# Banks, queue order and order of products at both ends of a fused attention kernel

**Profile.** How to read it: one execution, slowest core, us unless ns; L and a number is a source line. 1 busy time by engine, 2 the same in 40 slices (tenths; PEclk the granted TensorE clock), 3 DMA queues, 4 the chain that set the end, 5 groups by cost and what they waited for, 6 DMA issues and landing times.

```text
span 259.3 us, 7034 instructions
## 1 busy us (share of the span) xinstructions
PE 244.4 (94%) x2746; PEld 191.7 (74%) x2752; DVE 186.6 (72%) x474; ACT 146.4 (56%) x284; POOL 101.5 (39%) x139
## 2 busy tenths in 40 slices
PE   7979999999999999999999999999969889999984
PEld 7844467786687678777777778787758778888853
DVE  3586688676833686777887897856556879998995
ACT  1333454454445887665776667666707157877772
POOL 2161113342302568335662688365500023434430
PEclk9979799999999999999999999999979999999999
DMA  6999999970079001100110000000000000010001
GB/s 210 374 382 402 396 399 370 379 278 3 1 223 335 10 0 47 40 3 4 40 43 3 4 3 0 3 3 4 3 0 3 3 1 3 0 43 20 21 25 61
DMA packets 15378, 26.83 MB, mean 103 GB/s; under 512 B 1233, under 2 KB 8689, under 8 KB 15345
## 3 DMA queue, kind: packets, MB, share of 16 engines
q1 hardware_dynamic: 14848, 26.28, 28.3%
q10 hardware_dynamic: 496, 0.10, 0.2%
HBM read 25.33 MB, written 1.05 MB: 102 GB/s over the span
## 4 chain that ended last, share of the span: by engine, by line
PE 66%; DVE 17%; issue 5%; POOL 5%; ACT 3%; DMA 2%; SPq 0%; DVEq 0%; POOLq 0%; ACTq 0%
PE b L1331 11%; PE b L1092 7%; PE b L1373 7%; PE b L1093 6%; PE b L1094 6%; PE b L1350 5%; PE b L1254 3%; PE b L1206 3%; PE b L1250 3%; PE b L1257 3%; PE b L1172 2%; DVE yT_lo L964 2%; PE b L1503 2%; DMA xwq<-in_xWq 2%; DVE smk L910 2%
## 5 line engine op out<-in xcount | busy, mean ns | idle before, releaser
L593 ACT ACTIVATE phi<-b 128x512 f32<-128x512 f32 x48 | 26.0, 598 | 15.3 <-PE b L1331 15.3
L842 DVE TENSOR_TENSOR x_lo<-b,x_hi 128x512 fp32r<-128x512 f32 x32 | 21.7, 688 | 16.8 <-ACT x_hi L460 16.7
L343 POOL TENSOR_TENSOR lnr<-lnv,mh 128x1 f32<-128x1 f32 x16 | 8.8, 552 | 60.8 <-DVE lnv L709 60.8
L400 POOL TENSOR_TENSOR sq_lo<-sq_sum,sq_hi 128x512 fp32r<-128x512 f32 x16 | 20.6, 1287 | 25.9 <-ACT sq_hi L460 25.9
L518 ACT ACTIVATE sq<-b 128x512 f32<-128x512 f32 x32 | 19.3, 603 | 18.2 <-PE b L1094 18.2
L394 POOL TENSOR_TENSOR sq_sum<-sq,sq 128x512 f32<-128x512 f32 x16 | 20.7, 1293 | 21.7 <-ACT sq L518 21.7
L1092 PE MATMUL b<-nT_lo,wp_hi 128*128 128x512 f32 x64 | 26.8, 419 | 0.1
L1373 PEld LDWEIGHTS b<-va,smk 128*64 128x64 f32 x512 | 18.3, 142 | 11.3 <-issue 7.2
L1373 PE MATMUL b<-va,smk 128*64 128x65 f32 x512 | 21.8, 232 | 5.0 <-DVE y L932 2.8
L1093 PE MATMUL b<-nT_hi,wp_lo 128*128 128x512 f32 x64 | 25.1, 391 | 0.0
L1094 PE MATMUL b<-nT_hi,wp_hi 128*128 128x512 f32 x64 | 25.0, 391 | 0.0
(11 more groups left out here) (178 smaller groups left out, 628.6 us busy)
## 6 DMA issues: line engine op xcount, KB each, us to landing
cT<-in_ctxT SPq DMA_DIRECT2D x8, 1028.0 KB, 12.0
cn<-in_ctx SPq DMA_DIRECT2D x8, 1024.0 KB, 10.6
wv_raw<-in_aWv SPq DMA_DIRECT2D x1, 1024.0 KB, 14.2
wp_raw<-in_aWq SPq DMA_DIRECT2D x4, 256.0 KB, 4.8
wp_raw<-in_aWk SPq DMA_DIRECT2D x4, 256.0 KB, 5.0
w_raw<-in_w2T SPq DMA_DIRECT2D x1, 1024.0 KB, 5.7
wo<-in_aWo SPq DMA_DIRECT2D x1, 1024.0 KB, 8.3
w_raw<-in_w1T SPq DMA_DIRECT2D x1, 1024.0 KB, 5.1
```

The costliest lines, as they stand in the source:

```text
L400: nc.gpsimd.tensor_tensor(sq_lo[n % 2][:], sq_sum[:], sq_hi[n % 2][:].bitcast(F32), ALU.subtract).then_inc(sq_l, 1)
L593: nc.scalar.activation(phi(n, a)[:], feature_bank(a), ACT.Exp).then_inc(f_exp, 1)
L842: nc.vector.tensor_tensor(x_lo[n % 2][r][:], proj_bank(n, r), x_hi[n % 2][r][:].bitcast(F32), ALU.subtract).then_inc(x_l, 1)
```

**Timings so far.**

- time, median of 3 (lowest, highest): 260.74 us (260.09, 263.33)
- the profiled execution's own time, its span: 261.14 us, 259.3 us
- PE busy: 244.4 us (94%)
- DVE busy: 186.6 us (72%)
- ACT busy: 146.4 us (56%)
- POOL busy: 101.5 us (39%)
- mean granted TensorE clock: 0.979
- moved by DMA: 26.83 MB

**Reference program.**

```python
x = x + cross_attention(layernorm(x), ctx)   # 32 batches, 32 queries x 257 keys, width 256, one head
x = x + favor_attention(layernorm(x))        # 16 heads of 64, 128 exponential features, causal:
#   phi(a) = exp(a @ Wf - |a|^2/2) / sqrt(128)
#   y_t = sum_{s<=t} (phi(q_t).phi(k_s)) v_s / (sum_{s<=t} phi(q_t).phi(k_s) + 1e-6);  out = y @ Wo
x = x + ffn(layernorm(x))                    # ternary weights, 8-bit rounding of activations, 256 -> 1024 -> 256
```

**Modification.**

- `clc` is cleared by DVE, and a selecting matrix `spread` is built from the identity; `last_keys` is one 128x128 by 128x512 product in place of four with one row each. The four results come at other places and in other banks.
- xwq and bv are loaded by ACT's queue, the identity by SP's; cT(2) is issued ahead of wv_raw.
- PE computes v1 ahead of u and qk. DVE takes v1 and the bias of groups 0 and 1 ahead of the statistics of groups 2 and 3, and normalises those two behind the first softmax bias. xT(1) and qk(1) come later in the first group. `scores` waits for the two halves of qk apart.
- The statistics of groups 6 and 7, and avT of group 1, are moved on DVE. POOL splits xwv only after the first softmax bias.
- Numerator 23 goes to bank b1 instead of b7, and the waits of 24 and 26 change with it.
- `attention(15)` comes behind the two transposes of group 0, and DVE masks it ahead of outputs 28 to 31.

```diff
@@ -150,6 +150,7 @@
         xwv_hi = z.take("xwv_hi", [P, DC, D], F32R)
         xwv_lo = z.take("xwv_lo", [P, DC, D], F32R)
         av = z.take("av", [P, D])
+        spread = z.take("spread", [P, P])
         feat = z.take("feat", [P, 2, NF])
         ones = z.take("ones", [P, P])
         avT_hi = z.take("avT_hi", [P, DC, P], F32R)
@@ -178,7 +179,7 @@
         b4, b5, b6, b7 = b45[:, 0, :], b45[:, 1, :], b67[:, 0, :], b67[:, 1, :]
 
         def last_bank(j):
-            return (b2[:], b6)[j % 2]
+            return (b2[:], b0[:], b2[:], b6)[j]
 
         def qk_bank(j, m):
             return (b7, b6)[m][:, 0:D] if j < 2 else b7[:, m * D:(m + 1) * D]
@@ -196,7 +197,7 @@
             return {13: b0[:], 14: b2[:], 15: b4}.get(u, b6)
 
         def value_bank(v):
-            return {25: b6, 26: b1[:], 27: b0[:], 29: b3[:], 30: b5, 31: b6}.get(v, b7)[:, 0:HALF * VW]
+            return {23: b1[:], 25: b6, 26: b1[:], 27: b0[:], 29: b3[:], 30: b5, 31: b6}.get(v, b7)[:, 0:HALF * VW]
 
         def head_order(n):
             return (2, 3, 0, 1) if n < STEPS - 1 else (0, 1, 2, 3)
@@ -206,7 +207,7 @@
 
 
         ld_x = [sem(f"ld_x{i}") for i in range(3)]
-        ld_cl, cl_mm, cl_cp = sem("ld_cl"), sem("cl_mm"), sem("cl_cp")
+        ld_cl, cl_zero, cl_sel, cl_mm, cl_cp = sem("ld_cl"), sem("cl_zero"), sem("cl_sel"), sem("cl_mm"), sem("cl_cp")
         ld_m, ld_bq, ld_bk, ld_ident, ld_bv = (sem(n) for n in ("ld_m", "ld_bq", "ld_bk", "ld_ident", "ld_bv"))
         ld_c, ld_wv, ld_xwv, ld_w1, ld_w2, ld_mask, ld_wo = (
             sem(n) for n in ("ld_consts", "ld_wv", "ld_xwv", "ld_w1", "ld_w2",
@@ -283,17 +284,18 @@
 
             load_x(0, 0, 2)
             load_weight(xwk, xWk, ld_m)
-            load_weight(xwq, xWq, ld_m)
+            sp.dma_start(ident[:], ident_d).then_inc(ld_ident, 16)
             load_cT(0)
             load_x(1, 2, 4)
             load_cn(0)
             load_weight(xwv, xWvT, ld_xwv)
-            sp.dma_start(bvb[:], bv.rearrange("(a d) -> a d", a=1).broadcast_to([P, D])).then_inc(ld_bv, 16)
             load_cT(1)
             load_x(2, 4, NG)
             load_cn(1)
+            load_cT(2)
             load_weight(wv_raw, aWv, ld_wv)
-            for g in range(2, 5):
+            load_cn(2)
+            for g in range(3, 5):
                 load_cT(g)
                 load_cn(g)
             for g in range(5, NG):
@@ -347,6 +349,7 @@
             x_rstd(0)
             x_rstd(1)
             pool.wait_ge(ln_out[0], 4)
+            pool.wait_ge(sc_bias, 1)
             pool.wait_ge(ld_xwv, 16)
             nc.gpsimd.tensor_copy(xwv_hi[:], xwv[:]).then_inc(split1, 1)
             pool.wait_ge(split1, 1)
@@ -533,19 +536,19 @@
                 cols = slice(HALF_E * hh, HALF_E * (hh + 1))
                 copy(wv_hi[:, :, cols], wv_raw[:, :, cols]).then_inc(wv_h, 1)
 
+            act.dma_start(xwq[:], xWq.rearrange("(c p) d -> p c d", p=P)).then_inc(ld_m, 16)
             act.dma_start(bqk[:, 0, :], bq).then_inc(ld_bq, 16)
             act.dma_start(bqk[:, 1, :], bk).then_inc(ld_bk, 16)
-            act.dma_start(ident[:], ident_d).then_inc(ld_ident, 16)
             last = ctx[:, 2 * P, :].rearrange("(g b) d -> b g d", b=BG)
+            act.wait_ge(cl_zero, 1)
             for b in range(BG):
                 act.dma_start(clc[T * b:T * b + 1], last[b:b + 1]).then_inc(ld_cl, 16)
+            act.dma_start(bvb[:], bv.rearrange("(a d) -> a d", a=1).broadcast_to([P, D])).then_inc(ld_bv, 16)
             act.wait_ge(m_mm, 1)
             copy(m_hi[:], b4.rearrange("p (c d) -> p c d", c=DC)).then_inc(m_h, 1)
             xT(0)
             qk(0)
             for i in range(NG + 1):
-                if i == 0:
-                    xT(1)
                 if 0 <= i - 1:
                     avT(i - 1)
                 if 0 <= i - 2:
@@ -558,14 +561,18 @@
                     exp(i)
                 if 0 <= i - 3:
                     vcopy(i - 3, 1)
-                if i < 2:
-                    clcopy(i)
+                if i == 0:
+                    clcopy(0)
+                if i == 1:
+                    clcopy(2)
                 if i < NG:
                     pTc(i)
                 if i == 0:
+                    xT(1)
+                    clcopy(1)
                     qk(1)
-                if 1 <= i <= 2:
-                    clcopy(i + 1)
+                if i == 1:
+                    clcopy(3)
                 if i == 3 or i == 5:
                     qk((i + 1) // 2)
                 if 0 <= i - 2:
@@ -744,10 +751,15 @@
 
             nc.vector.memset(mh[:], -0.5).then_inc(setup_dve, 1)
             nc.vector.memset(neg_half[:].bitcast(F32), -0.5).then_inc(setup_dve, 1)
+            nc.vector.memset(clc[:], 0.0).then_inc(cl_zero, 1)
             dve.wait_ge(ld_x[0], 16)
             stats(0, 0, 2)
             x_norm(0)
             x_norm(1)
+            dve.wait_ge(ld_ident, 16)
+            nc.vector.tensor_copy(spread[:].rearrange("p (b t) -> p b t", t=T),
+                                  ident[:].rearrange("p (b t) -> p b t", t=T)[:, :, 0:1].broadcast_to([P, BG, T])
+                                  ).then_inc(cl_sel, 1)
             dve.wait_ge(m_h, 1)
             nc.vector.tensor_tensor(m_lo[:], b4.rearrange("p (c d) -> p c d", c=DC), m_hi[:].bitcast(F32),
                                     ALU.subtract).then_inc(m_l, 1)
@@ -755,14 +767,12 @@
             dve.wait_ge(u_mm, 1)
             nc.vector.tensor_copy(bqk[:, 2, :], b2[:, 0:2 * DC].rearrange("p (c t) -> p c t", c=DC)[:, :, 0]
                                   ).then_inc(u_cp, 1)
-            dve.wait_ge(ld_x[1], 16)
-            stats(0, 2, 4)
-            x_norm(2)
-            x_norm(3)
             dve.wait_ge(v1_mm, 1)
             nc.vector.tensor_copy(v1b[:], b3[:, 0:D + 2]).then_inc(v1_cp, 1)
             dve.wait_ge(v1_cp, 1)
             t_bias(0)
+            dve.wait_ge(ld_x[1], 16)
+            stats(0, 2, 4)
 
             def avT(g):
                 dve.wait_ge(avT_h, g + 1)
@@ -853,20 +863,24 @@
                                         ALU.subtract).then_inc(wv_l, 1)
 
             for i in range(NG + 1):
+                if i == 2:
+                    avT(i - 1)
                 if i < NG:
                     softmax_bias(i)
-                if 0 <= i - 1:
+                if 0 <= i - 1 and i != 2:
                     avT(i - 1)
                 if 0 <= i - 2:
                     nT(i - 2)
                 if i == 0:
-                    xT(1)
-                    t_bias(1)
+                    x_norm(2)
+                    x_norm(3)
                 if i == 2:
                     split_wv_low(0, 0)
                     split_wv_low(0, 1)
                 if i < NG:
                     inverse_sum(i)
+                if i == 2:
+                    stats(0, 6, 8)
                 if 0 <= i - 1:
                     settle()
                     x1(i - 1)
@@ -875,15 +889,17 @@
                     x2_norm(i - 1)
                 if i == 3 or i == 5:
                     t_bias((i + 1) // 2)
+                if i == 0:
+                    xT(1)
                 if i < NG:
                     avc(i)
                 if i == 0:
+                    t_bias(1)
                     dve.wait_ge(ld_x[2], 16)
                     stats(0, 4, 6)
                 if i == 1:
                     x_norm(4)
                     x_norm(5)
-                    stats(0, 6, 8)
                 if i == 2:
                     split_wv_low(1, 0)
                     split_wv_low(1, 1)
@@ -970,11 +986,9 @@
             masked(14)
             yTc(0, 0)
             yTc(0, 1)
-            outputs(28)
-            outputs(29)
             masked(15)
-            outputs(30)
-            outputs(31)
+            for v in range(28, 32):
+                outputs(v)
 
 
             def x2(g):
@@ -1161,12 +1175,12 @@
                     mm.then_inc(qk_mm, 1)
 
             def scores(g):
-                if g % 2 == 0:
-                    pe.wait_ge(qk_cp, g + 2)
                 pe.wait_ge(ld_cT[g % CB], 16 * (g // CB + 1))
                 if g >= 1:
                     pe.wait_ge(sc_exp, g)
                 for c in range(DC):
+                    if g % 2 == 0:
+                        pe.wait_ge(qk_cp, g + 1 + c)
                     for b in range(BG):
                         at = (g % HALF) * P + T * b
                         mm = pe.matmul(b1[T * b:T * (b + 1), 0:L], qkT[g // HALF][:, c, at:at + T],
@@ -1186,15 +1200,13 @@
             def last_keys(j):
                 if j == 0:
                     pe.wait_ge(ld_cl, 16 * BG)
+                    pe.wait_ge(cl_sel, 1)
                     pe.wait_ge(u_cp, 1)
-                if j == 1:
+                if j == 2:
+                    pe.wait_ge(cl_cp, 1)
+                if j == 3:
                     pe.wait_ge(qk_cp, 4)
-                if j >= 2:
-                    pe.wait_ge(cl_cp, j - 1)
-                for b in range(BG):
```

(29 more changed lines are left out.)

**Effect.** Change in run time: -2.5%.

| | before | changed |
|---|---|---|
| time, median (lowest, highest; runs) | 260.41 us (258.61, 263.33; 4) | 253.25 us (253.03, 253.47; 4) |
| ratio, 95% interval | | 0.9747 (0.9695 to 0.9799) |
| the profiled execution's own time, its span | 261.14, 259.3 us | 253.28, 251.5 us |
| PE busy | 244.4 us | 239.7 us (95%) |
| mean granted TensorE clock | 0.979 | 1.0 |

The account below looks back on a forecast made before the run. Two short chains, PE and DVE handing work over at the start and the step loop's end, were taken to bound the kernel, not transfers. 1.5 + 2.2 + 1.0 + 1.8 = 6.5 us, less 0.4, gave 254.6 us, range 251.3 to 258.6.

Parts of the forecast that it names:

- the start: Before the first softmax: v1 and the bias of groups 0 and 1 first, two normalisations behind it; 1.5 us.
- the gap: Loop's end: with b1 for numerator 23, the next numerators follow at about 188.3 instead of 190.52; 2.2 us.
- the clock behind it: Last numerators and exponents at the loop's end: slow after PE idled, granted clock 0.7; about 1.0 us back without the gap.
- the reordering at the end: Loop's end: one score product behind the transposes, 1.07 us, and DVE not stopping for the last numerators, 0.71; 1.8 us.
- the squares of the last step: Loop's end: they may hold the exponents until about 189.5; counted within the 1.0 us.
- the first term: Behind the last exponents: one of the two score products ahead of the transposes goes behind them; 1.07 us.
- the dense products: Last context rows, four products on PE: making them dense gives no more than a few tenths.
- xwq on the second queue: At the start: loading xwq on a second queue may add some tenths.
- Absorption: Context loop: part of the start's gain is absorbed there; 0.4 us taken off.
- The other side: Late xT(1), qk(1) delay the second group while clearing clc holds DVE; about 263 us; slower by over 2%: 0.03.

**Why the prediction was right, and which step was not.**

The forecast was 254.6 us, faster with a range of 251.3 to 258.6; 253.25 us was measured. That it came so near is in part luck: the start gave 1.0 us more than forecast, the gap and the clock behind it 0.8 us more, and the reordering at the end 0.6 us less.

**Main cause, the end of the step loop.** PE stood idle there for 2.54 us because the product called numerator 24 shared its PSUM bank with numerator 23, which DVE had not divided yet. With 23 in a bank of its own, 24 runs as soon as its masks are ready. That alone, one bank and the waits that go with it, shortened the end by 3.98 us in the trace, half of the 7.8 us between the spans (258.12 against 260.62 us timed, ratio 0.9884, 0.9801 to 0.9967): 2.43 us of wait, forecast as 2.2, and 1.55 us of clock, forecast as 1.0. The forecast had held part of the clock's gain back for the squares of the last step, and they did not delay the exponents.

**The clock term at the end.** The forecast said that the products behind the gap ran slow because PE had idled, and this held. Filling the idle time with nine products that nobody reads, the wait unchanged, made the numerators 1.15 instead of 1.93 us and the exponents 2.16 instead of 2.92, and the kernel 1.2 us faster (ratio 0.9954, 0.9921 to 0.9987). The Trainium skill, *TensorE: Matmul & The Clock Gate*, Part 1, says that throttled is the default state and activity releases it; this pair of traces agrees: the clock was 0.50 from 192 to 194 us without the nine products and 1.00 with them. The slow clock is not paid each time: with the start changed and the gap still there, three of ten executions had a mean clock of 1.0, and they took 1.5 us less than the five at 0.992 or 0.993.

**Reordering masks, transposes and outputs.** The forecast was 1.8 us: 1.07 for a score product that goes behind the transposes, and 0.71 for DVE no longer stopping for the last numerators. It was 1.18 us, the difference between the changed kernel's end and the one with the bank alone, both from step 14 on. The step that missed is the first term. From the end of the exponents to the first copy of the transposes it took 3.87 us before and 3.56 now, so 0.31 instead of 1.07; from there to the first residual sum 7.67 and 6.80, so 0.87 instead of 0.71. The term had only DVE and PE in it. ACT copies the transposes, and in the changed kernel it starts to load the gelu table at 190.77 us, just before the transposes start at 190.91; the load takes 1.28 us, and the copy begins at 192.27. Before, the load ran from 197.43 to 198.71, beside the last score product and the transposes, and the copy began at 199.24. The Trainium skill, *ScalarE: Activation LUTs*, "What ACT_TABLE_LOAD costs", gives about 1283 ns for such a load; the trace agrees. Whether an earlier load would give the missing time back was not tried.

**The start: 1.5 us forecast, 2.5 us measured.** The forecast laid 1.25 us on taking POOL's power and two normalisations off the path to the first softmax, and "no more than a few tenths" on the dense products for the last context rows. For the clock at the start it had no term, though two of the three low slices lie there. This is the step that failed. The changes of the start alone brought 2.5 us (ratio 0.9905, 0.9868 to 0.9942). With the one-row products put back into the changed kernel, a stretch at 0.50 came back right behind them, the ratio went from 0.9747 to 0.9800, 1.4 us, and in the traces the way from the first products to step 14 became 1.45 us longer. The intervals of the two ratios overlap, but the mean clock was 1.0 in all four executions with dense products and 0.986 to 0.993 in all four without. A dense product takes hardly less time than four one-row products (1.02 against 1.06 us); its gain is in what runs behind it. About 1.1 us are then left for the order and the queues together, by subtraction, near the forecast for them.

**The dense products without the order.** Alone, in the old order, they gave 0.9968 (0.9920 to 1.0017): the clock of the profiled execution stayed at 1.00 from 12 to 32 us, but the mean clock was below 0.992 in four of ten executions, as it was in 16 of 38 of the kernel before. In the old order PE waits 1.8 to 2.3 us for the first softmax; in the new order that wait is gone. Which of the moves in the new order matters was not separated. The first softmax did come 1.54 us earlier, but the bias and the statistics that had been put behind it then stood ahead of the second one: beside the trace with the dense products and the old order, the lead was 1.42 us at the first softmax, 0.56 at the second and 0.40 at the loop's last. What xwq on the second queue gave is open, as the ranges overlap: the first products started at 5.58 to 6.18 us in the three traces that have it, and at 5.99 to 6.46 in the five that do not.

**Absorption.** 0.4 us were taken off the start for what the context loop would swallow. Between the two traces with dense products, the old order and the new, both with the clock at 1.00 there, it swallowed 1.0 of the 1.4 us that the order gave, 0.6 more than forecast. The tail passed the rest on: the spans of the whole change differ by 7.8 us, and 7.84 us are counted up to the first residual sum.

**The other side.** The forecast named a way to a slower kernel: the second group held back, and DVE kept busy by a clear. The transposes and products of the second pair of groups (xT(1), qk(1)), now behind the first softmax, did not hold back the second group, whose softmax starts at 20.98 us, 22.81 before, and clearing clc took 1.76 us while x was still in transfer (DVE went on waiting for x for 0.84 us behind it).

**What to carry to other kernels.**

Where TensorE idles for a few microseconds in front of long products, price the idle time twice: the wait, and the clock in what follows. One profiled execution says what a low stretch costs, and not how often it comes; for that, compare the mean clock over many executions. Look for a shared PSUM bank whose reader is slow, and ask what one more bank would start; if the wait can't be closed, products nobody reads in the gap are worth trying, counted so that they end inside it. When an engine's order is changed to feed another sooner, follow the deferred work to the next group, and look at what the third engine is doing then, its table loads included.

**What the runs showed of the hardware.**

- The granted clock fell to 0.50, the lower of its two levels (1.2 GHz), behind 2.54 us without a product, and stayed there for about 3.4 us (kernel before; 1.36 us of the stretch 190 to 192 us by its mean of 0.66, and all of 192 to 194). In the trace with nine products of 0.23 us in the same place it stayed at 1.00.
- It also fell while PE was busy without a pause: in the changed kernel with one-row products, behind two sets of four of them (1.92 us), it was 0.50 from 16 to 18 us. Two dense products at the same place, 1.98 us, left it at 1.00. Busy time in the profile doesn't tell these apart.
- One low stretch of about 3.4 us lowers the mean clock of an execution by 0.007 (0.993 with one, 0.979 with three) and costs about 1.5 us: 256.73 to 257.10 us at 1.0 against 258.30 to 258.86 at 0.992 or 0.993, eight executions of the kernel with the start changed alone. A stretch can be longer: with the bank changed alone, one at the start lasted from 16 to 23 us.
- How often it falls differs between executions of one kernel: of 38 executions of the kernel before, 22 had a mean clock of 0.992 or more and 16 less. The changed kernel had 1.0 in all four of its executions, and these agree within 0.44 us.
- The eight records of the first products took 1.99 us in the changed kernel, 2.15 before and 3.79 in the run with nine added products, whose code up to there is the same as before; the granted clock reads 1.00 in each. What slowed them was not tested.
